# Attention and wave block on one core: opening over two DMA queues, spans of the last unit in the order 3 2 0 1, four finish sets, last heads of the last block normalised on chip

**Profile.** The page is one execution under the profiler, slowest core; times in us unless marked ns, Lnnn a source line. Parts: engine busy times, 40 slices in busy tenths (PEclk is TensorE's granted clock), DMA queues, the critical chain, the costliest instruction groups (busy, mean ns, idle before and its releaser), DMA issues.

```text
span 2151.9 us, 37562 instructions
## 1 busy us (share of the span) xinstructions
PE 2035.5 (95%) x12864; PEld 862.2 (40%) x12864; DVE 1594.1 (74%) x2868; ACT 1291.5 (60%) x1622; POOL 873.5 (41%) x1250
## 2 busy tenths in 40 slices
PE   5899999999999999999999999999999999999983
PEld 3333433344434443344433444333543444434421
DVE  5887787887777777887777778787777777787711
ACT  1346667566666656656566656756666665766571
POOL 4526252444335353353534344343544435322321
PEclk8899999999999999999999999999999999999996
DMA  6312223142222222222132212222222222211211
GB/s 174 88 60 71 81 63 94 36 116 61 75 67 67 91 65 86 81 65 91 57 92 78 83 46 74 84 71 72 81 84 63 67 91 59 87 54 32 75 46 45
DMA packets 119865, 159.87 MB, mean 74 GB/s; under 512 B 30710, under 2 KB 82294, under 8 KB 119670
## 3 DMA queue, kind: packets, MB, share of 16 engines
q1 hardware_dynamic: 118848, 155.09, 24.3%
q10 hardware_dynamic: 828, 2.39, 0.3%
HBM read 88.97 MB, written 50.86 MB: 65 GB/s over the span
## 4 chain that ended last, share of the span: by engine, by line
PE 81%; DVE 6%; issue 4%; ACT 4%; DMA 2%; POOL 1%; SPq 1%; POOLq 0%; DVEq 0%
PE banks L775 22%; PE banks L736 20%; PE banks L759 19%; PE banks L693 5%; PE banks L704 5%; DVE chunk_max L961 4%; ACT probs L848 3%; PE banks L734 3%; PE banks L683 3%; PE banks L720 2%; DVE xin L904 1%; SPq L533 1%; DMA xin<-x 1%; PE banks L672 1%; PE banks L665 1%
## 5 line engine op out<-in xcount | busy, mean ns | idle before, releaser
L961 DVE TENSOR_REDUCE chunk_max<-banks 128x1 f32<-128x512 f32 (+3 forms) x2240 | 1402.7, 670 | 383.2 <-PE banks L736 367.2
L848 ACT ACTIVATE probs<-banks 128x1024 f32<-128x1024 f32 (+3 forms) x1280 | 1072.3, 898 | 577.2 <-PE banks L759 559.0
L736 PE MATMUL banks<-stack_k,stack_q 96*128 96x512 bf16 (+3 forms) x2560 | 834.3, 353 | 23.4 <-DVE chunk_max L961 18.5
L759 PE MATMUL banks<-stack_q,stack_k 99*128 99x512 bf16 (+3 forms) x2560 | 687.4, 350 | 21.2 <-ACT probs L848 15.9
L775 PE MATMUL banks<-probs,v_one 128*17 128x512 f32 (+3 forms) x5120 | 534.9, 536 | 3.6 <-POOL probs L1096 3.6
L736 PEld LDWEIGHTS banks<-stack_k,stack_q 96*128 96x128 bf16 x2560 | 248.0, 98 | 396.2 <-DVE chunk_max L961 172.3
L759 PEld LDWEIGHTS banks<-stack_q,stack_k 99*128 99x128 bf16 x2560 | 224.3, 98 | 266.6 <-ACT probs L848 113.3
L1096 POOL TENSOR_SCALAR_AFFINE_SELECT probs<-probs 128x512 f32<-128x512 f32 x256 | 162.0, 637 | 334.2 <-ACT probs L848 333.1
L775 PEld LDWEIGHTS banks<-probs,v_one 128*17 128x17 f32 x5120 | 118.0, 97 | 286.3 <-issue 224.2
L734 PE MATMUL banks<-diag_mask,ident_bf 128*128 128x128 bf16 x1024 | 201.9, 222 | 8.9 <-DVE chunk_max L961 6.4
L734 PEld LDWEIGHTS banks<-diag_mask,ident_bf 128*128 128x128 bf16 x1024 | 98.8, 97 | 153.8 <-DVE chunk_max L961 80.9
(11 more groups left out here) (88 smaller groups left out, 1128.8 us busy)
## 6 DMA issues: line engine op xcount, KB each, us to landing
split<-parts SPq DMA_DIRECT2D x64, 384.0 KB, 2.6
stack_q<-split SPq DMA_DIRECT2D x384, 64.0 KB, 2.2
stack_k<-split SPq DMA_DIRECT2D x384, 64.0 KB, 2.2
sums<-o_raw SPq DMA_DIRECT2D x64, 256.0 KB, 2.3
rot<-raw SPq DMA_DIRECT2D x254, 64.0 KB, 2.0
xin<-x SPq DMA_DIRECT2D x16, 512.0 KB, 4.2
heads_t<-sums SPq DMA_DIRECT2D x28, 256.0 KB
mid<-x SPq DMA_DIRECT2D x14, 512.0 KB, 4.1
```

Of the source, the lines that this page charges most:

```text
L736: mm = nc.tensor.matmul(bank[:, n * wide:(n + 1) * wide], stack_q[u % 2][0:SPLIT_ROWS, t, h + n, j * P:(j + 1) * P], stack_k[u % 2][0:SPLI ...
L759: mm = nc.tensor.matmul(scores_bank[h][:, w0:SPAN], stack_k[u % 2][0:ROWS, j // SUB, h, (j % SUB) * P:(j % SUB + 1) * P], stack_q[u % 2][0 ...
L848: nc.scalar.activation(probs[:, g % PROBS, 2 * pair:2 * pair + 2, w0:SPAN], scores_pair[pair][:, :, w0:SPAN], ACT.Exp).then_inc(s_exp, 1)
L961: nc.vector.tensor_reduce(to, bank[:, 0:count * wide].rearrange("p (h n) -> p h n", h=count), AX.X, ALU.max).then_inc(s_emptied["DVE"], 1)
```

**Starting point.**

| what | value |
|---|---|
| time, median of 3 runs (lowest, highest) | 2158.34 us (2155.21, 2161.27) |
| profiled execution: its own time, its span | 2153.69 us, 2151.9 us |
| PE busy | 2035.5 us (95%) |
| VectorE (DVE) busy | 1594.1 us (74%) |
| ScalarE (ACT) busy | 1291.5 us (60%) |
| GpSimd (POOL) busy | 873.5 us (41%) |
| start of the first score product (L759) | 61.30 us |
| start of the copy of the last sums (L856) | 2102.92 us |
| mean granted TensorE clock | 0.978 |

**Task.**

```python
x = L0_attn_x                                    # (4, 2048, 256), float32
h = layernorm(x, eps=1e-5)
Q, K, V = split(h @ w_qkv)                       # 16 heads of 16
Q, K = rope(Q), rope(K)
attn = softmax(where(causal, Q @ K.T / 4, -1e9)) # per head, 2048 x 2048
x = x + (attn @ V).reshape(4, 2048, 256) @ w_proj + b_proj
h = layernorm(x, eps=1e-5)
real = h @ cos(theta + theta_noise)
imag = h @ sin(phi + phi_noise)
out = x + sqrt(real * real + imag * imag)
```

**Patch.** The four spans of the last unit are scored in the order 3 2 0 1, and the blocks are finished in that order, each of the last four with a set of buffers of its own. In the first five spans ScalarE's queue issues half of the swaps and all fetches of keys; the rope of the first three spans is on VectorE, where before it was the first alone; tables beyond span 0, the rows of ones and the weights of units 2 and 3 are loaded later; ten products of the identity run ahead. For the last block the first twelve heads take the old way through memory and are projected early, and the last four are normalised on chip: a product spreads their denominators over the rows, VectorE inverts and multiplies, and a second product adds them. Its squares, root, sum and store are in two halves, the sums on VectorE in place of GpSimd.

```diff
+FIRST = 1
+LAST = (3, 2, 0, 1)
+def in_turn(last):
+    first = [(u, t) for t in range(SPANS) for u in range(FIRST)]
+    middle = [(u, t) for u in range(FIRST, UNITS - 1) for t in range(SPANS)]
+    return first + middle + [(UNITS - 1, t) for t in last]
+PROJECTED = in_turn(range(SPANS))
+SCORED = in_turn(LAST)
+PLACE = {span: i for i, span in enumerate(PROJECTED)}
+TURN = {span: i for i, span in enumerate(SCORED)}
+STEPS = [(u, t, j) for u, t in SCORED for j in range(SUB * (t + 1))]
+FIRST_STEP = {(u, t): g for g, (u, t, j) in enumerate(STEPS) if j == 0}
+LAST_STEP = {u: g for g, (u, t, j) in enumerate(STEPS)}
...
+ROPE_DVE = 3
+HELP = 5
+WARM = 10
...
+FINISHED = [SPANS * b + t for b in range(BATCH) for u, t in SCORED if u == GROUPS * b + GROUPS - 1]
 def finish_set(n):
-    return n % 2 if n >= BLOCKS - SPANS else 0
+    return max(0, n - (BLOCKS - SPANS))
+FINAL = BLOCKS - 1
+SETS = SPANS
+EARLY_HEADS = HEADS - HG
...
+                if i < ROPE_DVE:
+                    job(("rope", u, c, n), "DVE", 0.44 if n in (3, 5) else 0.69, at, after, 0.03 if n < ROPE_OPS - 1 else None)
                 else:
                     job(("rope", u, c, n), "POOL", 0.7 if n in (3, 5) else 1.28, at, after)
...
+            if i < HELP:
+                job(("fetch_k", u, c), "ACT", 3.6, at, [("keep", u, c)], 2.2)
+            job(("fetch", u, c), "SP", 2.7 if i < HELP else 5.4, at, [("keep", u, c), ("scores", LAST_STEP.get(u - 2), 1)], 2.2)
...
+            if n == FINAL:
+                job(("weights",), "SP", 0.8, at - 0.4, projected, 3.0)
+                job(("spread",), "PE", 0.85, at, [("lift", unit, t), ("lead", n, 1), ("weights",)])
+                with_bank(("spread",), ("spread",), "DVE", 3.6, at)
+                job(("divide",), "DVE", 0.7, at, [("out", ("spread",))])
+                for a in range(2):
+                    job(("proj", n, a), "PE", 0.9, at + 0.1, [("divide",), ("proj", n, a - 1)])
+                    with_bank(("proj", n, a), ("proj", n, a), "DVE", 0.65, at + 0.1, [("out", ("lead", n, a))])
...
+                elif j % 2:
+                    a = j // 2
+                    job(("power", n, a), "DVE", 0.7, at + 0.3, [("out", ("wave", n, j))])
+                    job(("modulus", n, a), "ACT", 0.6, at + 0.4, [("power", n, a), ("modulus", n - 1), ("modulus", n, a - 1)])
+                    job(("add", n, a), "DVE", 0.7, at + 0.4, [("modulus", n, a)])
+                    job(("final", n, a), "SP", 0.4, at + 0.4, [("add", n, a), ("final", n - 1), ("final", n, a - 1)], 3.0)
...
-        denominators = sb("denominators", [P, 2, HEADS * SPAN // P])
-        late = x_t[:, :, :].rearrange("p k n -> p (k n)").rearrange("p (a n) -> p a n", a=4)
-        mid = [sb("mid", [P, SUB, DIM]), late[:, 0, :].rearrange("p (j d) -> p j d", j=SUB)]
-        heads_t = [sb("heads_t", [P, KT, SPAN]), late[:, 1, :].rearrange("p (k n) -> p k n", k=KT)]
-        inverse3 = [sb("inverse3", [P, KT, SPAN]), late[:, 2, :].rearrange("p (k n) -> p k n", k=KT)]
-        squares = [sb("squares", [P, 2, 2 * DIM]), late[:, 3, :].rearrange("p (j n) -> p j n", j=2)]
+        by_head = sb("denominators", [P, 2, HEADS * SPAN // P])
+        late = [x_t[:, :, :].rearrange("p k n -> p (k n)")]
+        late += [stack[0][:, :, :, :].rearrange("p c h n -> p (c h n)").bitcast(F32) for stack in (stack_q, stack_k)]
+        late = [t.rearrange("p (a n) -> p a n", a=4) for t in late]
+        mid = [sb("mid", [P, SUB, DIM])] + [t[:, 0, :].rearrange("p (j d) -> p j d", j=SUB) for t in late]
+        heads_t = [sb("heads_t", [P, KT, SPAN])] + [t[:, 1, :].rearrange("p (k n) -> p k n", k=KT) for t in late]
+        inverse3 = [sb("inverse3", [P, KT, SPAN])] + [t[:, 2, :].rearrange("p (k n) -> p k n", k=KT) for t in late]
+        squares = [sb("squares", [P, 2, 2 * DIM])] + [t[:, 3, :].rearrange("p (j n) -> p j n", j=2) for t in late]
+        denominators = [by_head[:, 0, :], by_head[:, 1, :]] + [t[:, 0, 0:HEADS * SPAN // P] for t in squares[2:]]
...
+        late_wproj = wqk[:, 0, :, :].rearrange("p k n -> p (k n)")
+        spread = wqk[:, 1, 0, :]
+        last_heads = turned
...
-                    for own, other in HALVES[0:2] if i == 0 else HALVES:
+                    for own, other in HALVES[0:2] if i < HELP else HALVES:
                         sp.dma_start(rot[own:own + 32, i % 2, :], raw[other:other + 32, i % 2, :]).then_inc(s_rot[i % 2], 16)
...
-                    for side, (stack, sources) in enumerate(((stack_q, Q_PARTS), (stack_k, K_PARTS))):
-                        for slot, part in enumerate(sources):
-                            tile = stack[u % 2][slot * HD:(slot + 1) * HD, c, :, :]
-                            rows = split[i % 2, part, side * P // 2:(side + 1) * P // 2, :]
-                            sp.dma_start(tile.rearrange("p h n -> p (h n)"), rows.rearrange("(d h) n -> d (h n)", h=HG)).then_inc(s_fetch[i % 2], 16)
+                        sp.wait_ge(s_scores, 2 * LAST_STEP[u - 2] + 2)
+                    for side in range(1 if i < HELP else 2):
+                        for slot in range(SLOTS):
+                            sp.dma_start(*slot_copy(u, c, side, slot)).then_inc(s_fetch[i % 2], 16)
...
+                def load_last_weights():
+                    filled(sp, ("qk", UNITS - 1, SPANS - 1, KT - 1))
+                    sp.dma_start(late_wproj, w_last).then_inc(s_last_weights, 16)
+                    sp.dma_start(spread, spreader).then_inc(s_last_weights, 16)
+                def store_last(a):
+                    rows = slice(2 * a, 2 * a + 2)
+                    sp.wait_ge(s_last_add, a + 1)
+                    sp.dma_start(out_v[FINISHED[FINAL]][:, rows, :], mid[finish_set(FINAL)][:, rows, :]).then_inc(s_out[finish_set(FINAL)], 16)
...
-                sp.dma_start(wqk[:, 1:GROUPS, :, :], w_qk[1:GROUPS].rearrange("g p k n -> p g k n")).then_inc(s_wqk[1], 16)
+                sp.dma_start(wqk[:, 1, :, :], w_qk[1]).then_inc(s_wqk[1], 16)
...
+                        if name[1] == SPANS:
+                            sp.dma_start(wqk[:, 2:GROUPS, :, :], w_qk[2:GROUPS].rearrange("g p k n -> p g k n")).then_inc(s_wqk[2], 16)
...
+                def lead_out(a):
+                    pe.wait_ge(s_scaled, FINAL + 1)
+                    bank = bank_of(("lead", FINAL, a))
+                    heads = heads_t[finish_set(FINAL)]
+                    rest_rows = EARLY_HEADS * HD - P
+                    for j in range(2):
+                        at = (2 * a + j) * P
+                        to = bank[:, j * DIM:(j + 1) * DIM]
+                        nc.tensor.matmul(to, heads[:, 0, at:at + P], wproj[:, 0, :], start=True, stop=False)
+                        mm = nc.tensor.matmul(to, heads[0:rest_rows, 1, at:at + P], wproj[0:rest_rows, 1, :], start=False, stop=True)
+                    mm.then_inc(s_filled["DVE"], 1)
...
+                def spread_denominators():
+                    u, t = SCORED[-1]
+                    pe.wait_ge(s_lift, len(SCORED))
+                    pe.wait_ge(s_last_weights, 32)
+                    bank = bank_of(("spread",))
+                    nc.tensor.matmul(bank, spread, o_raw[:, TURN[u, t] % 2, :], start=True, stop=True).then_inc(s_filled["DVE"], 1)
+                def project_last(a):
+                    pe.wait_ge(s_divided, 1)
+                    bank = bank_of(("proj", FINAL, a))
+                    for j in range(2):
+                        at = (2 * a + j) * P
+                        mm = nc.tensor.matmul(bank[:, j * DIM:(j + 1) * DIM], last_heads[:, at:at + P], late_wproj, start=True, stop=True)
...
+                for _ in range(WARM):
+                    nc.tensor.matmul(scores_bank[HG - 1][:, 0:P], ident[:, :], ident[:, :], start=True, stop=True)
...
+                def fetch_keys(u, c):
+                    i = PLACE[u, c]
+                    act.wait_ge(s_keep[i % 2], 16 * (i // 2 + 1))
+                    for slot in range(SLOTS):
+                        act.dma_start(*slot_copy(u, c, 1, slot)).then_inc(s_fetch[i % 2], 16)
+                def load_tables():
+                    act.dma_start(cos_t[:, SPAN:SEQ], cosines[:, SPAN:SEQ]).then_inc(s_tables[1], 16)
+                    act.dma_start(sin_t[:, SPAN:SEQ], sines[:, SPAN:SEQ]).then_inc(s_tables[1], 16)
+                    for n in range(2):
+                        act.dma_start(stack_k[n][SPLIT_ROWS:ROWS, :, :, :].rearrange("m c h n -> m (c h n)").bitcast(F32), ones).then_inc(s_ones, 16)
...
+                def last_modulus(a):
+                    act.wait_ge(s_last_power, a + 1)
+                    part = power[finish_set(FINAL)][:, 2 * a:2 * a + 2, :]
+                    nc.scalar.activation(part, part, ACT.Sqrt).then_inc(s_last_modulus, 1)
...
-                for n, columns in enumerate((slice(0, SPAN), slice(SPAN, SEQ))):
-                    act.dma_start(cos_t[:, columns], cosines[:, columns]).then_inc(s_tables[n], 16)
```

(128 more changed lines are left out.)

227 lines of the change are left out of this document (124 added, 103 removed).

**Effect.** Change in run time: -1.7%.

| kernel | median, us (lowest to highest) | ratio to before, 95% interval |
|---|---|---|
| before | 2158.2 (2155.2 to 2161.3) | |
| changed | 2120.5 (2117.9 to 2123.4) | 0.9826, 0.9804 to 0.9847 |

The change takes off 37.7 us, where 26 were forecast. The profiled execution of the changed kernel took 2123.4 us with a span of 2121.4 us, the longest of its four; against the span before (2151.9 us) the two traces hold 30.5 us of it. Read the traces for where time sits, the medians for how much it is.

A forecast was written before the change was run, and what follows sets the result against it. The prediction took TensorE to be at its limit between opening and end, with gains only at the two ends: 11 us at the opening plus 15 at the end, 26 us less, giving 2132 us, between 2119 and 2147.

The forecast's parts named there:

- Between the opening and the end TensorE is at its limit, and there the change removes no work.: Middle of the kernel: the same products run, in the last unit in another order, so gains lie only at the ends.
- At the opening ... I take 11 us in all.: Opening: input 6 to 9 us sooner, fetches on two queues 2.6 us less, rope and swaps some more; 11 us.
- 10.5 us for the chain: 11 us less.: End, last sums to first projected half: on-chip work of 10.5 us replaces 21.3 us, mostly trips to memory; 11 us less.
- Finishes of long spans that start earlier fill part of it, 3 us ... less 2 for the finish of span 0.: Near the end: earlier finishes fill part of TensorE's 6 idle us of 30, saving 3; span 0's finish costs 2.
- In halves on VectorE about 5.5, 3 less.: After the last square: 8.8 us become about 5.5 with halves on VectorE, 3 us less.

**Why the time was near the forecast and the reasons were not.**

The time fell from 2158.2 to 2120.5 us, where 2132 (2119 to 2147) was forecast. The range held by luck: two large causes were missing from the sum or nearly so, two large terms in it were worth nothing, and the errors offset each other.

**The main cause is the pair of a constant in the plan and the order of the last spans.** The constant is TURN_COST, the price that plan() assumes when TensorE's list turns between value products (the probabilities times the values) and any others; it went from 0.10 to 0.13 us. Alone in the kernel before it brought 15.9 us (2157.8 to 2142.0), and taken out of the changed kernel it cost 20.2 (2120.5 to 2140.7). The order 3 2 0 1 brought 15.2 us on top of the changed plan() with nothing else of the change (2140.3 to 2125.1), and with the order 0 1 2 3 put back in the changed kernel it cost 16.4 (to 2136.9). Everything else together, opening, the last heads normalised on chip, the last block in halves and four sets of buffers, is the step from 2125.1 to 2120.5, which overlapping intervals do not resolve.

**"Between the opening and the end TensorE is at its limit, and there the change removes no work."** This step failed. The number of products stays, but 95% busy is not 95% at its peak: a turn costs TensorE time that the page counts as busy. The order of TensorE's list is set by plan(), and a higher price of a turn makes fewer of them, 586 for 636 in the kernel before with the constant alone. The timeline of the changed kernel shows the price of one. In this piece a product of 512 columns is followed by value products:

```profile
1000.03 0.38 PE L875 MATMUL banks<-stack_k,stack_q 96*128 96x512 bf16 x1
1000.34 1.91 PE L912 MATMUL banks<-probs,v_one 128*17 128x512 f32 x16
```

A little later the same product is followed by one of its own kind of shape:

```profile
1003.51 0.38 PE L875 MATMUL banks<-stack_k,stack_q 96*128 96x512 bf16 x1
1003.73 0.49 PE L857 MATMUL banks<-wv,x_t 128*128 128x128 f32 x3
```

The next starts 0.31 us after the first in the one case and 0.22 in the other, and it reads float32 in both: 0.09 us for the way in. The value products are 17 columns wide and go to four places of the bank, and the others use the whole width. The Trainium skill's page TensorEngine Tiling (Array Packing), section Tiling Modes, says that a change of tiling mode drains the engine; by that rule a turn costs time whoever is ready, and the 0.09 us agree. The way out costs about as much: behind a step of four value products over 512 columns the next four start 0.41 to 0.42 us after the last of them, and another product 0.525 us after it, 0.10 to 0.12 more.

At 0.10 us a turn, 50 turns fewer are 5 us of the 15.9 (an estimate from these starts). Where the rest sits the traces show only in part. With the constant alone the span is 11.3 us shorter (2151.9 to 2140.6): TensorE is busy 6.6 us less and idle 4.7 us less. With the constant put back in the changed kernel the span is 16.4 us longer (2121.4 to 2137.8): busy 13.6 us more, idle 2.8 us more. There 46 turns more are 4.6 us by the same estimate, and the mean granted clock is 0.978 for 0.985, so that products took longer as well. The idle time ahead of the products for the maxima that VectorE ended moved with the constant: 18.5 us before, 9.4 with the constant alone, 9.7 in the changed kernel, 14.5 with the constant put back. Whether longer runs of one kind as such bring fewer waits and a higher clock, or these plans happen to fit the other engines better, is open: one other value of the constant was tried in each kernel and no more.

**"At the opening ... I take 11 us in all."** Nothing: the forecast was an input that lands 6 to 9 us sooner with fewer bytes ahead of it, and fetches shared by two queues, but with the opening put back the kernel took 2120.4 us against 2120.5. The step began with a misread row. The 14.7 us in the chain of waits are the transfer of the second input block. VectorE's timeline of the kernel before shows the first and the second:

```profile
5.43 1.41 DVE L891 BATCH_NORM_STATS2 stats<-xin 128x6 f32<-128x256 f32 x4 [3.89 <-DMA xin<-x]
17.04 1.40 DVE L891 BATCH_NORM_STATS2 stats<-xin 128x6 f32<-128x256 f32 x4 [5.87 <-DMA xin<-x]
```

In the changed kernel these two are at 5.26 and 10.92 us. A chain names what came last, and a row that names a tensor may be any of its buffers: the timeline of the reader tells which. So the second block did come some 6 us sooner, but bytes were moved, not removed. The late tables were issued just ahead of the first swaps of halves, whose step in the chain then took 10.4 us; with the tables back at the start the second block was late instead (17.7 us), the rope went on at 26 us in both, and the time was 2120.2. The Trainium skill's page DMA: Bandwidth & Descriptors, section Issuing engines are not separate DMA queues, says that transfers from different issuing engines interleave on the same 16 engines and that a second issuer saves only issue time. By that rule swaps on SyncE's queue also meet tables on ScalarE's, and the trace agrees: SyncE's first two swaps took 6.1 and 10.4 us to land with the tables issued just ahead, and 2.8 and 5.2 with the tables at the start. In each ten us from 10 to 60 us the transfer engines were busy for 0.60 to 0.79 of the time.

**"10.5 us for the chain: 11 us less."** The last four heads are normalised on chip in place of a trip through memory. The chain was sized about rightly: 9.6 us from the copy of the last sums to the first projected half in place of 22.0. It was worth nothing in the new order: with the last four heads back through memory the kernel took 2119.7 us. The wait that it shortens is filled there by the finish of span 0's block, and when it is short that work runs ahead of the last sums or among them, and the last sums come 13.7 us later. In the old order, with nothing to fill the wait, the same edit is worth 6.3 us by the medians and 4 by the ratios to the kernel before, with overlapping intervals. Two remedies for one wait do not add.

**"Finishes of long spans that start earlier fill part of it, 3 us ... less 2 for the finish of span 0."** This is the worth of the new order. The mechanism was right and the size was not: 15 to 16 us in place of 1. I counted 6 idle us in one window of 30, and took the finish of span 0 behind the last sums for a cost. From 50 us ahead of the last sums to the end TensorE was idle for 42.4 us before and 17.7 after, and with the order put back for 23.5. In the two kernels that have the changed plan() and no more, and differ in the order alone, it was 40.7 us with 0 1 2 3 and 28.8 with 3 2 0 1. Turns do not explain it, as there are 586 with the order put back and 594 with it changed. The clock is a part of it: with the order put back the granted clock ahead of the last sums was 0.88 and behind them 0.65, in the changed kernel 1.00 and 0.77, and TensorE's busy time over the whole span was 2040.4 us with the old order and 2031.8 with the new one. That idle time set the clock ahead of the last sums is not shown: the kernel before was idle for 11.0 of those 50 us at 0.97, the one with the order put back for 6.1 at 0.88.

**"In halves on VectorE about 5.5, 3 less."** The last block's squares, root, sum and store are in two halves. From the last square 5.4 us are left where there were 8.8. Whether the time has these 3.4 us was not tried alone; they fit within the 4.6 us of everything else.

**What to carry to other kernels.**

Read the whole diff for constants of the scheduler before reading it for mechanisms: a number that reorders the list of the limiting engine acts over the whole span, and "the same work" says nothing of turns and waits. When several edits aim at one wait, price the wait, not the edits, and ask of each what else could fill it. When a transfer is deferred, ask what it will now meet.

**What the runs showed of the hardware.**

- A turn from products over the full width to value products 17 columns wide cost 0.09 us (starts 0.31 us apart, otherwise 0.22 after a product of 512 columns), and the way back 0.10 to 0.12 us (0.525 us for 0.41 to 0.42). A page shows it as busy time, not idle.
- The granted clock was low at the end, where TensorE waited most: 0.65 in the 49 us behind the last sums of the kernel before, where it was busy for 17.6 us, and 0.77 to 0.85 where it was busy for 21 of 36, 29 of 44 or 20 of 35 us.
- Executions of the changed kernel differed with the mean granted clock: 2123.4 us at 0.985, 2117.9 us at 0.990.
- The inversion of 512 columns on VectorE took 3.36 us in the changed kernel, where 4 us were estimated from 0.56 us for 64 columns.
